# Reordering the weighings, the hidden state's low halves and the last batch of an attention and feed-forward kernel

**Profiler page.** One profiled execution on the slowest core, in us unless ns is written; L12 is line 12 of the kernel. 1 busy time (PEld: TensorE's weight loads), 2 busy tenths in 40 slices (PEclk: granted clock), 3 DMA queues, 4 the chain that ended last, 5 costly groups with the idle time before them and its releaser, 6 DMA issues.

```text
span 176.2 us, 3834 instructions
## 1 busy us (share of the span) xinstructions
PE 147.7 (84%) x1550; PEld 97.2 (55%) x1550; DVE 148.5 (84%) x256; ACT 115.1 (65%) x182; POOL 54.4 (31%) x57
## 2 busy tenths in 40 slices
PE   0008797978998899999999899999998999997991
PEld 0008672243376556754675467546754675686870
DVE  0799998999999979999878999994689999475672
ACT  2648896987996557498667354976562548965640
POOL 8700062999910076531000655310002331000000
PEclk9999999978999999999999999999999999999997
DMA  3899322606001323543830055447210000010001
GB/s 110 345 431 420 154 91 89 122 3 119 4 2 60 123 60 60 113 79 61 200 135 18 7 118 111 81 82 180 96 55 0 4 4 0 4 63 0 4 2 60
DMA packets 7146, 16.15 MB, mean 92 GB/s; under 512 B 920, under 2 KB 4184, under 8 KB 6744
## 3 DMA queue, kind: packets, MB, share of 16 engines
q1 hardware_dynamic: 5400, 10.52, 15.6%
q0 software_dynamic: 1440, 5.24, 15.1%
q10 hardware_dynamic: 288, 0.14, 0.4%
HBM read 6.43 MB, written 1.05 MB: 42 GB/s over the span
## 4 chain that ended last, share of the span: by engine, by line
PE 37%; DVE 22%; issue 6%; ACT 4%; POOL 2%; POOLq 1%; DVEq 0%; ACTq 0%
PE attn_ps L1128 7%; DVE row_max L703 7%; PE acc_ps L1055 4%; PE attn_ps L1027 4%; PE wide L1206 3%; PE wide L1101 2%; DVE hid L771 2%; PE attn_ps L1218 2%; PE wide L1106 2%; PE acc_ps L992 2%; PE turn_ps L992 2%; POOL hid_lo L292 2%; PE attn_ps L1170 2%; DVE bwd L628 1%; PE turn_ps L1183 1%
## 5 line engine op out<-in xcount | busy, mean ns | idle before, releaser
L703 DVE TENSOR_REDUCE row_max<-wide 128x4 f32<-128x1024 f32 (+1 forms) x24 | 28.8, 1218 | 1.1 <-PE wide L1081 1.1
L263 POOL TENSOR_TENSOR extra<-extra,k_t 128x512 f32<-128x512 f32 x7 | 9.7, 1382 | 62.6 <-DVE x_lo L728 43.8
L424 ACT ACTIVATE probs<-wide 128x1024 f32<-128x1024 f32 x24 | 23.9, 1021 | 4.3 <-PE wide L1106 3.3
L462 ACT ACTIVATE silu<-attn_ps,up_scale 128x256 f32<-128x256 f32 x24 | 11.3, 476 | 21.0 <-PE attn_ps L1027 20.9
L616 DVE TENSOR_TENSOR_SCAN fwd<-decay,ek 128x256 f32<-128x256 f32 x32 | 23.1, 770 | 0.0
L628 DVE TENSOR_TENSOR_SCAN bwd<-ek,decay 128x255 f32<-128x255 f32 x32 | 20.0, 677 | 0.0
L1226 PE MATMUL wide<-ones 128*128 128x128 f32 x24 | 4.5, 369 | 13.7 <-DVE fwd L822 13.7
L292 POOL TENSOR_TENSOR hid_lo<-hid,hid_hi 128x512 f16<-128x512 f32 x9 | 11.1, 1238 | 15.4 <-ACT hid_hi L469 15.4
L1027 PE MATMUL attn_ps<-x_lo,w_tern 128*128 128x256 f16 x96 | 13.9, 273 | 1.2 <-DVE x_lo L728 1.2
L1027 PE MATMUL attn_ps<-x_hi,w_tern 128*128 128x256 f16 x96 | 14.3, 274 | 0.6 <-DVE x_hi L722 0.6
L1128 PE MATMUL attn_ps<-probs,v_pad 128*32 128x256 f32 (+1 forms) x192 | 12.6, 334 | 0.7 <-ACT probs L424 0.6
(11 more groups left out here) (150 smaller groups left out, 336.7 us busy)
## 6 DMA issues: line engine op xcount, KB each, us to landing
stack<-halves SPq DMA_DIRECT2D x24, 128.0 KB, 2.1
fwd<-extra POOLq DMA_DIRECT2D x5, 512.0 KB, 5.2
fwd<-bwd POOLq DMA_DIRECT2D x5, 512.0 KB, 4.5
w_raw<-wup_d SPq DMA_DIRECT2D x1, 1024.0 KB, 11.3
w_raw<-wgate_d SPq DMA_DIRECT2D x1, 1024.0 KB, 13.0
w_raw<-wdown_d SPq DMA_DIRECT2D x1, 1024.0 KB, 15.0
out_d<-x_t SPq DMA_DIRECT2D x4, 256.0 KB, 2.9
wqkv<-wqkv_d SPq DMA_DIRECT2D x1, 768.0 KB, 7.0
```

What stands on the lines that cost most here:

```text
L424: nc.scalar.activation(probs[:, j, :], flat(wide[j % 2][:, :, :]), ACT.Exp, scale=SOFTMAX_SCALE).then_inc(prob_done, 1)
L462: nc.scalar.activation(silu[:, e % 2], up, ACT.Silu, scale=up_scale[:, 0:1]).then_inc(silu_done, 1)
L703: nc.vector.tensor_reduce(out, src, AX.X, ALU.max).then_inc(max_done, 1)
```

**Timings so far.**

- median of three runs: 177.93 us
- the profiled execution, its time: 177.95 us
- its span, first to last instruction: 176.2 us
- busy: TensorE, VectorE, ScalarE, GpSimd: 84%, 84%, 65%, 31% of the span
- mean granted TensorE clock: 0.984

**Computes.**

```python
def bi_wkv(r, k, v, w, u, time_emb):
    tf = sigmoid(sum(time_emb)); decay = exp(-exp(w)) * (0.5 + 0.5 * tf)
    ek = exp(min(k, 30)); ekv = ek * v
    nf, df = scan(a * decay + ekv, b * decay + ek)            # forward over the tokens
    nb, db = the same scan, backward
    euk = exp(min(u + k, 30))
    num, den = nf + nb - ekv + euk * v, df + db - ek + euk
    return sigmoid(r) * num / max(den, 1e-8) * (0.8 + 0.2 * tf)
x = x + attention(bi_wkv(x, k, k, w, u, cond))                 # softmax(q k^T / 4) v, out projection
x = x + (silu(y @ Wu) * (y @ Wg)) @ Wd    where y = bi_wkv(x, k, k, w2, u2, cond)
```

**Modification.**

- Passes of batches 1 and 2: TensorE does weighings 4 and 5 ahead of the queries' projection, and the values behind the output projection. ScalarE's row reciprocals, VectorE's `normalize` and `second_wkv` move from the next pass's start to the end of the pass, ahead of the queries' halves; a backward pair of scans moves behind them.
- The low halves of the third group move from GpSimd to VectorE, between gate 6 and the second pair of forward scans; the second scan of that pair moves behind the last halves.
- Batch 0's end loses a backward pair of scans, which is done in pass 1, one tile ahead of the first maxima and one behind. `second_wkv(0)` moves behind the residual.
- Tail: the high products of x go first, and a fourth tile is done by token halves. The last group's high halves move to ScalarE, behind its last `silu`, and only the low halves stay on VectorE, behind the last gate. The two tiles of the output go to two banks, are summed one by one, and are stored by a transfer each.

```diff
@@ SyncE
-            sp.wait_ge(y_done, B)
-            sp.dma_start(out_d[:, B - 1], x_t[:, B - 1]).then_inc(y_out_in, 16)
+            for ct in range(CT):
+                sp.wait_ge(y_done, B + ct)
+                sp.dma_start(out_d[:, B - 1, ct], x_t[:, B - 1, ct]).then_inc(y_out_in, 16)
@@ GpSimd, passes
-                low_hidden(b - 1, 2)
@@ ScalarE, passes
                     if b > 1:
-                        row_reciprocals(f)
                         extra_exp(1, b)
-                        copy_values(b)
                     nc.scalar.preload_act_table(ACT.Silu)
                     tanh_x1(f)
-                    if b == 1:
-                        copy_values(b)
+                    copy_values(b)
...
                         first_reciprocal(1, b)
+                        row_reciprocals(b)
                         high_halves(b + 1, 0)
@@ ScalarE, tail, behind the loop over e
+            for i in range(EG):
+                act.wait_ge(hid_done, ET * B - EG + i + 1)
+                act.wait_ge(down_done, NG * f + 2)
+                nc.scalar.activation(hid_hi[:, 1, i], hid[:, 1, i], ACT.Copy).then_inc(last_hi, 1)
@@ VectorE
-            def tail_halves(e):
+            def tail_low_half(e):
                 f, i = B - 1, e % EG
-                dve.wait_ge(hid_done, ET * f + e + 1)
-                dve.wait_ge(down_done, NG * f + 2)
-                nc.vector.tensor_copy(hid_hi[:, 1, i], hid[:, 1, i]).then_inc(last_hi, 1)
                 dve.wait_ge(last_hi, B + i)
                 nc.vector.tensor_tensor(hid_lo[:, 1, i], hid[:, 1, i], hid_hi[:, 1, i],
                                         ALU.subtract).then_inc(last_lo, 1)
-            def tail_low(g):
-                f = B - 1
+            def low_hidden(f, g):
+                dve.wait_ge(hidlo_done, (NG - 1) * f + g)
                 dve.wait_ge(hidhi_done, (NG - 1) * f + g + 1)
...
@@ VectorE, passes
                 if b:
-                    if b > 1:
-                        normalize(f)
+                    residual(f)
+                    if b == 1:
                         second_wkv(f)
-                        if more:
-                            backward(0, b + 1, 0)
-                        else:
-                            backward(1, b, 0)
-                    residual(f)
                     ffn_input(f)
+                    if b == 1:
+                        backward(0, 2, 0, (0,))
                     maxima(b, 0)
+                    if b == 1:
+                        backward(0, 2, 0, (1,))
                     gate(f, 0)
...
                     gate(f, 6)
-                    forward(1, b, 0)
+                    low_hidden(f, 2)
+                    forward(1, b, 0, (0,))
                     gate(f, 7)
                     last_halves(f)
+                    forward(1, b, 0, (1,))
...
                         backward(1, b + 1, 1)
+                    refine(1, b)
+                    normalize(b)
+                    second_wkv(b)
                     low_halves(b + 1, 0)
-                    refine(1, b)
+                    if b + 2 < B:
+                        backward(0, b + 2, 0)
+                    else:
+                        backward(1, b + 1, 0)
@@ VectorE, batch 0's end
-                    for half in (1, 0):
-                        backward(0, 2, half)
+                    backward(0, 2, 1)
+                    normalize(0)
                     first_product(1, 0)
-                    normalize(0)
+                    low_halves(1, 1)
                     second_product(1, 0)
-                    low_halves(1, 1)
-                    second_wkv(0)
                     low_halves(1, 0)
@@ VectorE, tail
                 if e % EG == 0 and g:
-                    tail_low(g - 1)
-                if g == NG - 1:
-                    tail_halves(e)
-            finish(f)
+                    low_hidden(f, g - 1)
+            tail_low_half(ET - 2)
+            tail_low_half(ET - 1)
+            for ct in range(CT):
+                dve.wait_ge(last_down, ct + 1)
+                nc.vector.scalar_tensor_tensor(x_t[:, f, ct, :], last_down_bank(ct), out_scale[:, 0:1], x_t[:, f, ct, :],
+                                               ALU.mult, ALU.add).then_inc(y_done, 1)
@@ TensorE, down: the last batch writes tile 0 to acc_ps and tile 1 to turn_ps, last_down counts each
+                            if b == B - 1 and g == NG - 1 and e == EG - 1 and half is hid_lo:
+                                mm.then_inc(last_down, 1)
@@ TensorE, passes
-                    if b > 1:
-                        values(b)
                     project(f)
-                    if b == 1:
-                        values(b)
+                    values(b)
...
                 weigh(b, 3)
-                queries_or_keys(b + 1, 0)
                 weigh(b, 4)
                 weigh(b, 5)
+                queries_or_keys(b + 1, 0)
@@ TensorE, tail
-            tail_up_gate(0, (0,))
-            tail_up_gate(1, (0,))
+            for part in range(2):
+                for e in range(2):
+                    tail_up_gate(e, (0,), part)
             tail_project(1)
             tail_up_gate(2, (0,))
-            for part in range(2):
-                for e in range(3):
-                    tail_up_gate(e, (1,), part)
+            tail_up_gate(3, (0,))
+            for e in range(3):
+                tail_up_gate(e, (1,), 0)
+            tail_up_gate(0, (1,), 1)
+            tail_up_gate(3, (1,), 0)
+            for e in range(1, 4):
+                tail_up_gate(e, (1,), 1)
             f = B - 1
-            for e in range(3, ET):
+            for e in range(4, ET):
                 tail_up_gate(e, (0, 1))
```

More of the change, by code:

```diff
@@ L168, in build @@
                              "down_done", "y_done", "y_out_in"))
-        last_hi, last_lo = (sem(n) for n in ("last_hi", "last_lo"))
+        last_hi, last_lo, last_down = (sem(n) for n in ("last_hi", "last_lo", "last_down"))
         tail_exp, tail_log = (sem(n) for n in ("tail_exp", "tail_log"))
@@ L178, in tokens_of, with last_down_bank @@
             return tile[:, :, h * P:(h + 1) * P]
+        def last_down_bank(ct):
+            return (acc_ps, turn_ps)[ct][:, ct, :]
         def pair(ap):
@@ L246, in _ @@
                     sp.dma_start(out_d[:, b - 1], x_t[:, b - 1]).then_inc(y_out_in, 16)
-            sp.wait_ge(y_done, B)
-            sp.dma_start(out_d[:, B - 1], x_t[:, B - 1]).then_inc(y_out_in, 16)
-            sp.wait_ge(y_out_in, 16 * B)
+            for ct in range(CT):
+                sp.wait_ge(y_done, B + ct)
+                sp.dma_start(out_d[:, B - 1, ct], x_t[:, B - 1, ct]).then_inc(y_out_in, 16)
+            sp.wait_ge(y_out_in, 16 * (B + 1))
         @block.gpsimd
@@ L1053, in down @@
                             at = (EG * g + e) * C + dt * P
-                            first = g == 0 and e == 0 and dt == 0 and half is hid_hi
-                            mm = nc.tensor.matmul(acc_ps[:, dt, :], w_tern[2][:, at:at + P],
+                            last = b == B - 1
+                            first = g == 0 and e == 0 and (dt == 0 or last) and half is hid_hi
+                            mm = nc.tensor.matmul(last_down_bank(dt) if last else acc_ps[:, dt, :], w_tern[2][:, at:at + P],
                                                   half[:, g % 2, e, :], start=first,
@@ L1058, in down @@
                                                   skip_group_check=True)
-                mm.then_inc(down_done, 1)
+                            if b == B - 1 and g == NG - 1 and e == EG - 1 and half is hid_lo:
+                                mm.then_inc(last_down, 1)
+                if not (b == B - 1 and g == NG - 1):
+                    mm.then_inc(down_done, 1)
             def rows(b, side, a, pair, n, lo, hi):
```

**Forecast.** The loop was taken to hang on the POOL transfer's landing, then VectorE and TensorE; the tail on TensorE. Batch 0's end -0.95, loop +0.8, last batch -1.4 sum to -1.55: from 177.95 to 176.4 us, range 174.7 to 178.2.

**Outcome.** The changed kernel takes 177.02 us (median of ten runs, 175.52 to 178.4) against 177.91 before (177.88 to 178.07). So the kernel is 0.9 us faster by the medians and 1.3 us by the ratio, where 1.55 was forecast. The spread was not forecast: it grew from 0.2 us to 2.9 us. The profiled execution took 177.24 us, with a span of 175.4.

The account below looks back on a forecast made before the run.

Parts of the forecast that it names:

- Batch 0's end: End of batch 0: two scans leave the path and return around the first maxima, where VectorE idles; -0.95 us.
- Third group's low halves: Moved from GpSimd to VectorE: TensorE gets them about 0.5 us earlier, booked only in the last batch, nothing in batches 1 and 2.
- Last batch: Tail: earlier low halves -0.5, fourth half-tile -0.2, conversions on ScalarE -0.6, two half outputs -0.1; sum -1.4 us.
- The send of the extra terms: Batches 1 and 2: it waits for the last forward scan, now behind the last halves, so goes out 1.4 us late.
- I keep the present durations: First POOL transfer, issue to issue, stays 5.67 us in batch 1, 5.24 in batch 2, though similar sends' rows show 4.4 and 5.4.
- L: Landing of the POOL transfer that VectorE's second denominator bound awaits; forecast at G + 14.6 (batch 1) and G + 14.1 (batch 2).
- G: Start of a batch's seventh feed-forward gate on VectorE, 9.30 us after the first; a stretch the forecast kept.
- Rival 2: First transfer takes 4.4 us instead of 5.4 and 5.0, landing 1.0 and 0.6 earlier: 174.8 us; chance 0.23.
- Rival 4: Transfers run into k's sends and VectorE's four scans of batch 1, each landing 1 us later: 178.4 us, slower; chance 0.07.
- rival 5: Low halves are hidden, the tail's chain stays, batch 0's gain pays the loop: about 177.9 us, no change; chance 0.06.
- All weighing ahead of q: Loop: row sums 1.9 us earlier, landing to next first gate 11.9 us; with the later send and queuing, loop +0.8.
- Rival 3: TensorE's clock falls behind its wait before the projection, 1.75 us per fall: one gives 178.15, two 179.9; chances 0.08 and 0.09.

Follow-up runs that it names:

- the early send: Changed kernel with the second forward scan back ahead of gate 7, so the extra terms are sent earlier: 173.32 us, 0.974 of before.
- the narrow products: Changed kernel plus 25 very narrow TensorE products, results unused, in the idle time at the end of pass 1: 174.29 us, 0.9806 of before.
- both remedies: Changed kernel with the second forward scan ahead of gate 7 and batch 2's two additions on VectorE instead of transfers: 174.83 us, 0.9827 of before.

**Why the prediction was right and wrong.**

The forecast was 176.4 us, the median 177.02, so direction and range held. But the prediction had named a dip of the clock near 92 or 128 us as a sign that it is wrong, and the clock stood at 0.50 from 128 to 130 us in the first profile and fell in one of the two others; the number held in part by luck. The parts:

**Batch 0's end:** -1.44 measured against -0.95 (-0.5 to -1.13). The mechanism held. The scans in front of and behind the maxima took 0.68 us each, uncaught. The undersized term is the saving: x's high halves start at 58.27 us instead of 59.58, 1.16 by the scans and 0.17 by a wait for ScalarE that is gone, and the idle times of the earlier trace rows swallowed the scans whole. VectorE's row before, then after:

```profile
59.58 0.76 DVE L722 SCALAR_TENSOR_TENSOR x_hi<-x,wkv 128x256 f16<-128x256 f32 x2 [0.17 <-ACT x L454]
...
58.27 0.76 DVE L728 SCALAR_TENSOR_TENSOR x_hi<-x,wkv 128x256 f16<-128x256 f32 x2
```

**Third group's low halves:** the meeting with GpSimd was rightly read (2.18 us of scans come back with it). The 0.5 us in the last batch measured about 0.6, with the early send. "Nothing in batches 1 and 2" was wrong by 0.1 to 0.3. In the changed kernel part of TensorE's gain ends in a wait which I did not foresee:

```profile
74.32 0.39 PE L1117 MATMUL wide<-mask_kq,identity_b 128*128 128x256 bf16 x2 [0.31 <-DMA stack<-neg_max]
```

**Last batch:** -1.42 against -1.4; the conversions' share, forecast -0.6, measured 0.67. Of the earlier trace rows, the wait of 0.74 us is down to 0.30 and the output goes out at 172.67 in two halves. The rows behind the last gate, of VectorE:

```profile
171.02 0.76 DVE L792 TENSOR_TENSOR hid_lo<-hid,hid_hi 128x256 f16<-128x256 f32 x2 [0.15 <-ACT hid_hi L596]
172.16 0.48 DVE L986 SCALAR_TENSOR_TENSOR x_t<-acc_ps,out_scale,x_t 128x256 f32<-128x256 f32 x1 [0.38 <-PE acc_ps L1068]
```

**The send of the extra terms:** its lateness (1.4 us) and its role were right; the step that failed is "I keep the present durations" for the first transfer. From issue to issue it took 4.70 us instead of 5.67 in pass 1 and 6.26 to 6.44 instead of 5.24 in pass 2, because the loads of instructions moved against it. For pass 2 the narrow products show that; for pass 1 it is argued: in the kernel before the load came 1.0 us ahead of the first byte (76.8 and 77.8), but the send also started beside a conversion. The two rows fit as well: the landing of 5.4 us had a load 0.4 us ahead of its first byte (100.8 and 101.2), the one of 4.4 us had it 3.6 us ahead (61.2 and 64.8). So L came to G + 13.75 and G + 15.2 to 15.4, not G + 14.6 and 14.1: 0.85 us sooner and 1.1 to 1.3 later. I had left the difference between 4.4 and 5.4 us unexplained, and later laid it to chance, when the DMA view, by queue, showed what stood beside each.

**Rival 2**, a first transfer of 4.4 us (174.8 us, chance 0.23), came true in pass 1 of the changed kernel, and in both passes once the load was moved: 174.29 us. **Rival 4**, each L 1 us later because of k's sends and the scans, is wrong in pass 1, where L came sooner; **rival 5** is wrong, since the last batch won its 1.4 us.

**All weighing ahead of q:** from L to the next first gate 11.72 us against 11.9, where the clock holds. In pass 1 that gives -0.51 where I had +0.6; in pass 2, without the fall, 36.42 us or +1.17 where I had +0.2. The sum over both, +0.7, is close to my +0.8 by two errors that cancel.

**Rival 3**, the clock, had 0.17 and decides between the executions: it falls in pass 2 alone, where the hole is 2.45 us and not 1.7; behind pass 1's 0.99 us no profile shows a fall. Its price of 1.75 us measured 1.68. The three profiles give 175.76 us without it and 177.24 twice with it, and six of the ten times of the result lie within 0.25 us of these two; the other four (176.1, 176.21, 176.8 and 178.4) are not explained. The forecast lies between them and describes neither. I treated the fall as something that the kernel has or has not; it has it in some executions only.

One rule of the Trainium skill that stood beside the prediction ("SBUF — State Buffer", "Who interferes with whom") would have let the send land sooner since no conversion runs beside it. In pass 2 it landed later, in 6.0 us, and in 4.4 with the load of instructions moved and VectorE's conversions where they were, so here the rule does not set it. Of loads of instructions the Trainium skill says ("Runtime: NRT & Kernel Launch", "Instruction fetch mechanics") that each engine's sequencer fetches the next block of 16 KiB through a DMA queue of its own while it executes, at a cost that is mostly hidden. The rows agree on the size (0.02 MB in a packet), and TensorE shows no idle time from 111.3 to 113.9; the cost was somebody else's, 1.6 us of a transfer. The Trainium skill also says that each DMA engine takes turns between its queues and switches only after a whole packet ("DMA: Bandwidth & Descriptors", "Queues, rings and completion order"). That would fit packets that come late from one engine; no row here shows the turns themselves.

**What to carry to other kernels.**

When an engine is relieved and a transfer comes to stand last, look first at when that transfer is issued: one scan of 0.68 us ahead of a gate instead of behind it made 3.7 us (173.32 against 177.02), and the version with the early send is the best of the study, 2.6% faster than before. But the time of issue is not all of these 3.7 us: with the late send kept and only the load of instructions moved, 2.7 of them came back (174.29). A transfer of varying duration is not chance until the DMA view has been read by queue for each of its instances, loads of instructions too. And before opening a hole like the 2.5 us here on TensorE, price it with a clock that may fall behind it, as a cost that some executions pay and others don't.

**What was not expected of the hardware.**

- A load of instructions (0.02 MB, one packet, about 1.2 us of one DMA engine) beside a 512 KB transfer went with a landing in 6.0 to 6.2 us, and with the load moved out of it the landing took 4.4. Adding 25 products that compute nothing moved that load by 2.8 us and made the kernel 2.7 us faster.
- The same hole (2.45 to 2.65 us) on TensorE was followed by 1.2 GHz in two executions and not in a third.
- In batch 0 the same code ran with no fall of the clock, with one that was over by 42 us, and with one that lasted beyond; in the last the first gate is 1.1 to 1.2 us later, and the kernel with both remedies, which differs only later, had a mean clock of 0.98 in all its four executions.
